# A transformer block on eight cores: the order of the work inside one pipelined step is changed

## The chip, the cores and the metric

One Trainium2 chip, 8 cores. Each core takes 8 of the 64 batch elements and works alone: no core waits for another. The metric is the device time of the slowest core in microseconds (us). The engines are PE (TensorE: matmuls and transposes), DVE (VectorE), ACT (ScalarE), POOL (GpSimd) and SP (SyncE, which here only issues DMAs).

## The reference

For every batch element, x is 256 tokens x 320 features, the context 77 x 192; 20 heads of 16.

```
h1 = ln(x);  x = attn(h1, h1, q1, k1, v1) @ o1 + b + x            # self-attention, 256 keys
h2 = ln(x);  x = attn(h2, context, q2, k2, v2) @ o2 + b + x       # cross-attention, 77 keys
h3 = ln(x);  a, g = split(h3 @ ff_w1 + b);  x = (a * gelu(g)) @ ff_w2 + b + x
attn: softmax(q k^T * dh**-0.5) v, per head;   all in float32
```

## The kernel before, in words

Every float32 operand of the projections is cut into two float16 parts (high and low), and a product is 8 matmuls instead of 3 (`split_passes`). The softmax needs the maximum of each row of scores: the scores are computed once in one orientation for the maxima (`maxima1`, `maxima2`), DVE reduces them (`reduce1`, `reduce2`), the maxima are turned by PE (`max_turn`), copied by ACT (`max_row`), spread by DMA into a row of the query tile (`spread_max`), and the scores are then computed again with the maximum subtracted (`scores1`, `scores2`) and exponentiated (`exps1`, `exps2`, ACT, 128 x 1024 or 77 x 1024 each).

The batch elements go through a software pipeline. Step i works on several at once: self-attention of element i (SELF), projections and maxima of i+1 (QKV), cross-attention of i-1 (CROSS), feed-forward of i-2 (FFN), first normalisation of i+2 (NORM1), storing of i-3 (LAST). Steps 2 to 5 have all of these, and are called steady here; step 6 has no NORM1, step 7 neither NORM1 nor QKV. Steps -2 to 1 fill the pipeline (and prepare the weights), step 8 (`tail_step`) and what follows empty it.

The order of each engine's work is written out by hand, in a `step` function for each engine; nothing is scheduled at run time. An engine that waits holds back all that stands behind it. One step on PE is, in order:

- **attention part** (`attention`): for T = 1 to 9 the self scores of two heads, with the products q and k of the next element (`qk`), the cross maxima (`maxima2`, units 0 to 7, at the T that `MAX2_AT` names) and the values of four heads (`values1`) between them; then for g = 0 to 4 the cross scores and values (`scores2`, `values2`), the transpose of the context (`ctx_turn`), and the keys and values of the context (`kv2`)
- **spread part**: feed-forward tiles 0 and 1 (`ff1`, `ff2`), the reciprocals of the softmax sums repeated over partitions (`spread_rec` of self and of cross), the values of the next element (`values`), the two output projections (`out_proj`) and tile 2
- **tiles part**: tiles 3 to 9 with the self maxima of the next element between them (`maxima1`, at the tile that `MAX_AT` names), the transposes of the second and third normalisation, `q2`, the turn of the self maxima (`max_turn(0)`, at `MT_AT`), the first self scores of the next step (`scores1(0)`), and last the transposes of the first normalisation (`normalised_input`)

A feed-forward tile m is a chain over all engines: `ff1` (PE), `gelu` (ACT), `ff_product` (DVE), `ff_hi` (ACT), `ff_lo` (POOL), `ff2` (PE), and each has two buffers.

PSUM has 8 banks. Banks 0 to 3 are two slots of two banks, which the units of a step (scores, maxima, projections) take in turn (`units_of`, `ring`); a unit waits until the unit before it in its slot has been read. The next step starts at slot 0 again, so in the kernel before the last two units of a step and the first two of the next are: `tr2` in slot 1, `st 0` in slot 0, `st 1` in slot 0, `st 2` in slot 1. Banks 4 and 5 hold the attention values, the feed-forward tiles and the transposes of the first normalisation (`ps_t0`); banks 6 and 7 hold the products of `ff2`, then q and k, the cross maxima and the context.

The layer norm of element i+2 (`layer_norm(0)`: statistics on DVE; `rstd` on POOL; `normalise(0)` on DVE) stands at tiles 8 and 9, after `normalise3`, the last pass of the third normalisation, which is at tile 8 too.

Of the kernel before, what the change touches and what calls it, by code (L numbers as in the profile page):

```python
# [28 lines left out]
P = 128  # L29
# [11 lines left out]
def xattn_block(nc, t, out):  # L41
# [19 lines left out]
    with ctx:  # L61
# [101 lines left out]
        x_loaded, c_loaded = Event("x_loaded", 16), Event("c_loaded", 16)  # L163
# [20 lines left out]
        rec_done = [Event(f"rec_done{a}", 6) for a in range(2)]  # L184
# [20 lines left out]
        MAX2_AT = {3: (0, 1), 4: (2, 3), 5: (4, 5), 6: (6, 7)}  # L205
        MT2_AT, RECIPROCAL_AT = 7, 4

        QK_SELF, QK_CROSS, CTX_AT = {7: 0, 8: 1}, {1: 2, 2: 3, 3: 4}, 3
# [3 lines left out]
        MT_AT, TR2_AT = 8, 9  # L212
# [20 lines left out]
        def units_of(on):  # L233
# [12 lines left out]
            next_step = [(("mt", 0), QKV, mt_row[0], 1), (("v", 0), QKV, v_copied, KT), (("st", 0), QKV, exp_done[0], 1)]  # L246
# [153 lines left out]
        def _(sp):  # L400
            def load_x(e):

                sp.wait_ge(ln_done[0].sem, ln_done[0].at(e - 1))
                sp.wait_ge(xb_done[0].sem, xb_done[0].at(e - 1))
                sp.dma_start(x_in[:], t["x"][e]).then_inc(x_loaded.sem, 16)

# [58 lines left out]
            def step(i):  # L465

                on = streams_of(i)
                if SELF in on:
                    load_ctx(i)
                if i == 0:  # L470
# [19 lines left out]
                if NORM1 in on:  # L490
                    load_x(i + 2)
                if i == 0:
# [11 lines left out]
            sp.dma_start(sel[:], t["c_sel"]).then_inc(sel_loaded.sem, 16)  # L504

# [6 lines left out]
        def _(pool):  # L512
# [35 lines left out]
            def add_bias(k, e):  # L548


                src, dst, bias = ((x_in[:], xb1[:], bias1), (x1[:], xb2[:], bias2), (x2, xb3, bias3))[k]
                if k == 0:
                    pool.wait_ge(x_loaded.sem, x_loaded.at(e))
# [7 lines left out]
                if k < 2:  # L561
                    pool.wait_ge(resid[k].sem, resid[k].at(e - 1))
                else:
# [82 lines left out]
            def step(i):  # L646
# [7 lines left out]
                if FFN in on:  # L654
                    add_bias(2, i - 2)
                tile(0)
# [11 lines left out]
                if QKV in on:  # L668
                    add_bias(0, i + 1)
# [4 lines left out]
                for m in range(6, NM):  # L674
                    tile(m)
                    if m == 8 and NORM1 in on:
                        rstd(0, i + 2)
# [24 lines left out]
        def _(act):  # L702
# [1510 lines left out]
```

## Time and profile before

| | |
|---|---|
| median of 2 runs | 734.2 us (732.08 to 736.32) |
| the profiled execution | 734.28 us |
| its span on core 4, the slowest | 732.7 us |
| spans of the other cores | 718.3 to 727.9 us |
| busy on core 4 | PE 82%, DVE 65%, ACT 42%, POOL 25% |
| steady steps | about 74 us each |

The span runs from the first to the last instruction of a core. The rows below are of core 4. A row of the timeline is: start, duration, engine, line, operation, output<-inputs, shape, count, and in brackets how long the engine had been idle before it and what released it.

### The profile page before, as it was taken

The page shows a single profiled execution, that of the slowest core. Times are in us where ns is not written, and L with a number is a line of the kernel's source. Part 1 is how long each engine was busy: PE and PEld are TensorE (multiplying, and loading weights), DVE is VectorE, ACT ScalarE, POOL GpSimd, SP SyncE. Part 2 cuts the span into 40 slices and gives each one's busy share as a digit, 9 for nine tenths or more (in the row PEclk, how much of TensorE's full clock was granted, in tenths as well). Part 3 has the DMA queues.
Part 4 walks back from the last instruction along what each step waited for, and adds up shares of the span by engine and source line. Part 5 has one row for each costly group of instructions (what it writes and reads, how often), then busy time and mean ns, then how long its engine had stood idle before and what let it go on. Part 6 is the DMA issues. An engine that isn't in the chain of part 4 may idle for free.

```text
span 732.7 us, 17096 instructions; the slowest of 8 cores (718.3 to 732.7 us)
## 1 busy us (share of the span) xinstructions
PE 602.6 (82%) x5754; PEld 424.7 (58%) x5754; DVE 475.8 (65%) x1016; ACT 309.4 (42%) x449; POOL 185.4 (25%) x189
## 2 busy tenths in 40 slices
PE   5754956766489997999799979997999888987887
PEld 5522424444246784677457755775577547865776
DVE  3877776577846786678667876787579545542421
ACT  0244423633455236623653365336633572435232
POOL 4026033105210331033104320432033103320322
PEclk9955866986769998999899999999999799998889
DMA  8831121050104010311032103210320020001000
GB/s 244 288 124 40 47 39 34 20 101 13 41 7 94 17 46 25 89 23 47 25 79 31 47 24 79 33 47 24 68 43 29 24 43 14 28 20 24 2 19 18
DMA packets 35891, 37.69 MB, mean 51 GB/s; under 512 B 10728, under 2 KB 31760, under 8 KB 35296
## 3 DMA queue, kind: packets, MB, share of 16 engines
q1 hardware_dynamic: 33408, 26.94, 15.0%
q10 hardware_dynamic: 2400, 9.67, 4.1%
q8 instruction: 49, 0.80, 0.5%
q14 instruction: 34, 0.28, 0.1%
HBM read 14.21 MB, written 2.62 MB: 23 GB/s over the span
## 4 chain that ended last, share of the span: by engine, by line
PE 61%; DVE 15%; issue 9%; ACT 6%; DMA 5%; POOL 2%; SPq 1%; ACTq 1%; DVEq 1%; POOLq 0%
PE ps L1066 35%; PE ps L1292 7%; PE ps L1195 6%; DVE m_q L1838 3%; PE ps L1158 2%; PE ps L1117 2%; ACT probs L824 2%; PE ps L1059 2%; PE ps L1139 2%; DMA probs<-in_v 2%; PE ps L1207 2%; PE ps L1169 2%; DVE rec L1862 1%; DVE rec_part L1859 1%; DMA q<-m_row 1%
## 5 line engine op out<-in xcount | busy, mean ns | idle before, releaser
L1066 PE MATMUL ps<-ah,w 128*128 128x256 f16 x960 | 157.8, 278 | 3.9 <-DVE ah L1763 2.3
L593 POOL TENSOR_TENSOR ff_l<-ff_g,ff_h 128x256 fp32r<-128x256 f32 x80 | 60.7, 758 | 313.3 <-ACT ff_h L860 313.0
L1066 PEld LDWEIGHTS ps<-ah,w 128*128 128x128 f16 x960 | 95.4, 99 | 26.6 <-issue 13.0
L824 ACT ACTIVATE probs<-ps,sc 128x1024 f32<-128x1024 f32 x80 | 85.8, 1111 | 59.1 <-PE ps L1158 58.9
L1838 DVE TENSOR_REDUCE m_q<-ps 128x4 f32<-128x1024 f32 x80 | 94.8, 1216 | 9.8 <-PE ps L1117 9.4
L1066 PE MATMUL ps<-al,w 128*128 128x256 f16 x320 | 89.0, 278 | 0.0
L850 ACT ACTIVATE ff_g<-ps,cvec,sc 128x256 f32<-128x256 f32 x80 | 45.0, 563 | 98.7 <-PE ps L1066 95.2
L1889 DVE SCALAR_TENSOR_TENSOR ff_g<-ps,cvec,ff_g 128x256 f32<-128x256 f32 x80 | 38.5, 481 | 56.5 <-ACT ff_g L850 54.0
L860 ACT ACTIVATE ff_h<-ff_g 128x256 fp32r<-128x256 f32 x80 | 33.3, 416 | 98.4 <-DVE ff_g L1889 90.5
L1292 PE MATMUL ps<-w_h,ff_h 128*128 128x320 f32 x160 | 56.7, 354 | 10.5 <-POOL ff_l L593 10.5
L1798 DVE COPY o_raw<-ps 128x256 f32<-128x256 f32 x80 | 33.2, 421 | 41.5 <-PE ps L1195 26.7
L833 ACT ACTIVATE probs<-ps,sc 77x1024 f32<-77x1024 f32 x40 | 44.4, 1110 | 26.8 <-PE ps L1169 26.5
L1195 PE MATMUL ps<-probs,v 128*32 128x256 f32 x640 | 50.9, 442 | 2.3 <-ACT probs L824 0.9
L1158 PE MATMUL ps<-q,k 64*128 64x256 f16 x320 | 36.0, 319 | 18.1 <-ACT probs L824 13.0
L1292 PE MATMUL ps<-w_h,ff_l 128*128 128x320 f32 x160 | 50.1, 313 | 0.0
L1292 PE MATMUL ps<-w_l,ff_h 128*128 128x320 f32 x160 | 49.9, 312 | 0.0
L1117 PE MATMUL ps<-k,q 63*128 63x256 f16 x320 | 33.4, 305 | 16.2 <-DVE m_q L1838 15.3
L1847 DVE TENSOR_REDUCE m_q<-ps 128x6 f32<-128x462 f32 (+1 forms) x64 | 32.8, 554 | 14.6 <-PE ps L1139 14.3
L579 POOL TENSOR_TENSOR o_l<-o_c,o_h 128x512 f16<-128x512 f32 x16 | 18.7, 1170 | 78.3 <-ACT o_h L840 78.3
L1292 PEld LDWEIGHTS ps<-w_h,ff_h 128*128 128x128 f32 x160 | 30.8, 192 | 13.2 <-issue 12.4
L1066 PE MATMUL ps<-ah,wqkv_h 128*128 128x256 f16 x120 | 34.5, 287 | 4.7 <-DVE qk_l L1776 2.3
L1773 DVE TENSOR_SCALAR qk_h<-ps,cvec 128x256 f16<-128x256 f32 x40 | 19.3, 482 | 28.1 <-PE ps L1066 28.1
(179 smaller groups left out, 1236.9 us busy)
## 6 DMA issues: line engine op xcount, KB each, us to landing
w<-in_w ACTq DMA_DIRECT2D x3, 1152.0 KB, 23.8
o_c<-o_raw SPq DMA_DIRECT2D x16, 192.0 KB, 3.7
x_in<-in_x SPq DMA_DIRECT2D x8, 320.0 KB, 2.9
out<-late SPq DMA_DIRECT2D x8, 320.0 KB, 2.2
q<-qk_h SPq DMA_DIRECT2D x16, 128.0 KB, 2.6
o_c<-o_raw SPq DMA_DIRECT2D x16, 128.0 KB, 3.8
q<-q_h SPq DMA_DIRECT2D x16, 128.0 KB, 2.1
k<-qk_h SPq DMA_DIRECT2D x14, 128.0 KB, 2.1
```

The source lines that it names most:

```text
L593: nc.gpsimd.tensor_tensor(ff_l[:, m % 2], ff_g[:, m % 2], ff_h[:, m % 2].bitcast(f32), ALU.subtract).then_inc(ffl_done.sem, 1)
L824: nc.scalar.activation(probs[:, T % NP, :], flat[s][:, :], ACT.Exp, scale=sc[:, E1:E1 + 1]).then_inc(exp_done[0].sem, 1)
L833: nc.scalar.activation(probs[0:J, g, :], flat[s][0:J, :], ACT.Exp, scale=sc[0:J, E2:E2 + 1]).then_inc(exp_done[1].sem, 1)
L850: nc.scalar.activation(ff_g[:, m % 2], ps_ff1[m % 2][:, N:2 * N], ACT.Gelu, scale=sc[:, D3:D3 + 1], bias=cvec[:, C_W1 + NM + m:C_W1 + NM + ...
L860: nc.scalar.activation(ff_h[:, m % 2], ff_g[:, m % 2], ACT.Copy).then_inc(ffh_done.sem, 1)
L1066: last = mm(dst, lhs, rhs, start=(n == 0), stop=(n == len(pairs) - 1))
L1117: last = mm(flat[s][:, (2 * h + q) * N:(2 * h + q + 1) * N], q4[64 * h:64 * h + 63, n, q * P:(q + 1) * P], k4[64 * h:64 * h + 63, n, :], s ...
L1158: last = mm(flat[s][:, (2 * h + k) * N:(2 * h + k + 1) * N], k4[64 * h:64 * h + 64, T, k * P:(k + 1) * P], q4[64 * h:64 * h + 64, T, :], s ...
L1195: last = mm(dst[32 * r:32 * r + 32, 0:N], v1[:, k, 4 * g + r, :], probs[:, T % NP, (2 * h + k) * N:(2 * h + k + 1) * N], start=(k == 0), s ...
L1292: last = mm(ps_f2[q][:, 0:D], lhs, rhs, start=(m == 0 and n == 0), stop=(m == NM - 1 and n == 2))
L1838: V.tensor_reduce(m_q[0][:, :, n, :], flat[s].rearrange("p (g k) -> p g k", k=N), AX.X, ALU.max, negate=True).then_inc(max_red.sem, 1)
L1889: V.scalar_tensor_tensor(ff_g[:, m % 2], ps_ff1[m % 2][:, 0:N], cvec[:, C_W1 + m:C_W1 + m + 1], ff_g[:, m % 2], ALU.add, ALU.mult).then_in ...
```

## The change

- **First normalisation into the attention part.** `layer_norm(0, i+2)` on DVE goes from tile 8 to g = 0 of the cross-attention, its two halves of the subtraction and multiplication (`normalise_x`) to g = 2 and 3, and `rstd(0)` on POOL to the start of the step. Since x is then read early, the residual gets its own copy: x is loaded a second time, straight into `xb1` (`load_xb`), and the bias is added in place. `load_x` moves to the start of SP's step. The transposes of x stay last on PE.
- **Cross maxima one per block.** `MAX2_AT` starts at T = 1 and has one unit at T = 2 to 5, instead of two at T = 3 to 6. DVE takes `tr_lo_part(0)` after the first two reductions. `max_row(1)` goes ahead of the exponential of T = 7.
- **Context early.** `ctx_turn` and `ct_parts` go from g = 3 to T = 3, in a bank of the attention values.
- **Slots apart.** `mt` gets slot 1, `tr2` slot 0, `st 0` slot 1: the first scores of the next step (`st 1`, slot 0) don't share one with `st 0`.
- **Third normalisation earlier.** `normalise3` goes from tile 8 to tile 6 on DVE; its transposes (`TR2_AT`) from after tile 9 to before it.
- **Feed-forward tile at the spread.** `ff1(2)` goes from after `out_proj(0)` to before `spread_rec(1)`; `ff2(0)` stays behind `out_proj(0)`. `gelu(2)` on ACT goes ahead of `out_hi_part(1)`, `tile(2)` on DVE ahead of `out_norm(1)`.
- **Reciprocals.** The cut of the reciprocals in three parts takes five writes instead of six.
- `add_bias(0)` on POOL goes from tile 3 to tile 6.

```diff
-        MAX2_AT = {3: (0, 1), 4: (2, 3), 5: (4, 5), 6: (6, 7)}
+        MAX2_AT = {1: (0, 1), 2: (2,), 3: (3,), 4: (4,), 5: (5,), 6: (6, 7)}
+        NORM_AT = {0: None, 2: 0, 3: 1}
-        MT_AT, TR2_AT = 8, 9
+        MT_AT, TR2_AT = 8, 8
-                turn = [(("mt", 0), QKV, mt_row[0], 1)] if key == MT_AT else []
+                turn = [(("mt", 0), QKV, mt_row[0], 1, 1)] if key == MT_AT else []
-                    units += [(("tr", 2), CROSS, tr_lo[2], 1)]
-                    units += [(("st", 0), QKV, exp_done[0], 1)]
+                    units += [(("tr", 2), CROSS, tr_lo[2], 1, 0)]
+                    units += [(("st", 0), QKV, exp_done[0], 1, 1)]
...
# SP
+            def load_xb(e):
+                sp.wait_ge(resid[0].sem, resid[0].at(e - 1))
+                sp.dma_start(xb1[:], t["x"][e]).then_inc(xb_loaded.sem, 16)
...
# POOL, step
                 if FFN in on:
                     add_bias(2, i - 2)
+                if NORM1 in on:
+                    rstd(0, i + 2)
...
# ACT, exps
+                    if T == MT2_AT and CROSS in on:
+                        max_row(1, i - 1, ps_f2[1])
                     if SELF in on and T:
                         exps1(T, i, tab["st", T][0])
-                    if T == MT2_AT and CROSS in on:
-                        max_row(1, i - 1, ps_f2[1])
...
# PE, attention and step
+                    if SELF in on and T == CTX_AT:
+                        ctx_turn(i, take_pv(0, 1, i, on, bank_of))
...
                     values(i + 1, take(tab, ("v", 0), i))
+                if FFN in on:
+                    ff1(2, i - 2, bank_of)
                 if CROSS in on:
                     spread_rec(1, i - 1, take(tab, ("rb", 1), i))
                 if SELF in on:
                     out_proj(0, i, take(tab, ("oproj", 0), i))
-                tile(2)
+                if FFN in on:
+                    ff2(0, i - 2, on)
...
# DVE, attention
+                    if g in NORM_AT and NORM1 in on and FFN in on:
+                        if g == 0:
+                            layer_norm(0, i + 2)
+                        else:
+                            normalise_x(NORM_AT[g], i + 2)
...
# DVE, reciprocal
-                for k in range(3):
-                    dve.wait_ge(rec_done[a].sem, rec_done[a].at(e, 2 * k + 1))
-                    V.tensor_copy(rec_part[a][:, k, :], rec[a][:]).then_inc(rec_done[a].sem, 1)
-                    if k < 2:
...
+                V.tensor_copy(hi, rec[a][:]).then_inc(rec_done[a].sem, 1)
+                V.tensor_tensor(mid, rec[a][:], hi, ALU.subtract).then_inc(rec_done[a].sem, 1)
+                V.tensor_tensor(rec[a][:], rec[a][:], hi, ALU.subtract).then_inc(rec_done[a].sem, 1)
+                V.tensor_tensor(lo, rec[a][:], mid, ALU.subtract).then_inc(rec_done[a].sem, 1)
...
# DVE, step
                 tile(1)
+                tile(2)
                 if CROSS in on:
                     out_norm(1, i - 1, tab["rb", 1][0])
...
-                    if m == 8 and CROSS in on:
+                    if m == 6 and CROSS in on:
                         normalise3(i - 1)
-                    if m == 8 and NORM1 in on:
-                        layer_norm(0, i + 2)
-                    if m == 9 and NORM1 in on:
-                        normalise(0, i + 2, i)
```

## Rows read from the trace of the kernel before

**Rows 1.** Span and mean granted TensorE clock, by core.

```profile
core 2: 718.3 us, clock 0.921
...
core 4: 732.7 us, clock 0.891
```

**Rows 2.** Busy time by stretch: stretch, length, busy us of each engine, granted clock, DMA.

```profile
426.57:454.36 27.79, 22.96 (x292) 13.11 (x293) 17.83 (x42) 18.51 (x21) 1.55 (x1) 1.00 0.24 58
352.11:380.96 28.85, 25.34 (x292) 13.93 (x293) 17.92 (x42) 18.51 (x21) 1.55 (x1) 0.88 0.21 56
...
573.60:599.95 26.35, 20.96 (x247) 10.27 (x247) 11.79 (x27) 17.84 (x20) 1.55 (x1) 0.81 0.14 30
454.36:467.77 13.41, 12.76 (x163) 10.66 (x159) 9.77 (x25) 5.65 (x10) 5.15 (x6) 1.00 0.33 58
394.37:420.38 26.01, 25.38 (x220) 20.08 (x219) 22.41 (x38) 7.89 (x16) 8.78 (x10) 1.00 0.11 32
```

**Rows 3.** Timeline, PE, from the turn of the self maxima into the next step.

```profile
420.38 0.38 PE L1148 MATMUL ps<-vecs,m_q 128*20 128x128 f32 x2
...
423.23 0.82 PE L1059 MATMUL ps<-vecs,xhat 128*128 128x128 f32 x6
...
426.57 0.39 PE L1292 MATMUL ps<-w_h,ff_h 128*128 128x320 f32 x1 [1.33 <-POOL ff_l L593]
...
428.80 0.61 PE L1158 MATMUL ps<-q,k 64*128 64x256 f16 x8 [0.44 <-ACT probs L824]
430.66 0.39 PE L1158 MATMUL ps<-q,k 64*128 64x256 f16 x4 [1.25 <-ACT probs L824]
```

**Rows 4.** Timeline, DVE, tiles 7 and 8 and the first normalisation.

```profile
417.48 2.34 DVE L1838 TENSOR_REDUCE m_q<-ps 128x4 f32<-128x1024 f32 x2
...
420.96 1.87 DVE L1737 SCALAR_TENSOR_TENSOR xhat<-xhat,rs,late 128x320 f32<-128x320 f32 x4
422.75 0.87 DVE L1704 BATCH_NORM_STATS2 stats<-x_in 128x6 f32<-128x320 f32 x2
```

**Rows 5.** The page's groups, the chain of a feed-forward tile: busy, mean ns | idle before.

```profile
L593 POOL TENSOR_TENSOR ff_l<-ff_g,ff_h 128x256 fp32r<-128x256 f32 x80 | 60.7, 758 | 313.3 <-ACT ff_h L860 313.0
...
L850 ACT ACTIVATE ff_g<-ps,cvec,sc 128x256 f32<-128x256 f32 x80 | 45.0, 563 | 98.7 <-PE ps L1066 95.2
L1889 DVE SCALAR_TENSOR_TENSOR ff_g<-ps,cvec,ff_g 128x256 f32<-128x256 f32 x80 | 38.5, 481 | 56.5 <-ACT ff_g L850 54.0
L860 ACT ACTIVATE ff_h<-ff_g 128x256 fp32r<-128x256 f32 x80 | 33.3, 416 | 98.4 <-DVE ff_g L1889 90.5
```

**Rows 6.** Timeline, ACT, the second exponential of the next step.

```profile
429.40 1.11 ACT L824 ACTIVATE probs<-ps,sc 128x1024 f32<-128x1024 f32 x1
```

**Rows 7.** Timeline, PE, the wait for the context's parts.

```profile
452.25 0.20 PE L1066 MATMUL ps<-ct_h,wkv_h 128*128 128x77 f16 x1 [0.72 <-DVE ct_h L1819]
```

**Rows 8.** Timeline, the cross output's chain: PE, then POOL's last part, then PE.

```profile
388.51 1.21 PE L1066 MATMUL ps<-rec_part,sel 80*128 80x64 bf16 x36 [0.66 <-DVE rec_part L1859]
...
393.28 0.68 POOL L582 TENSOR_TENSOR o_h<-o_c,o_h 64x256 f16<-64x256 f32 x1
...
394.37 0.31 PE L1066 MATMUL ps<-wo_h,o_h 128*128 128x320 f16 x1
```

**Rows 9.** Timeline, the cross reciprocals on DVE and what POOL does meanwhile.

```profile
385.97 0.22 DVE L1862 TENSOR_TENSOR rec<-rec,rec_part 80x64 f32<-80x64 f32 x1
...
386.59 0.99 DVE L1862 TENSOR_TENSOR rec<-rec,rec_part 80x64 f32<-80x64 f32 x1
...
386.31 1.19 POOL L579 TENSOR_TENSOR o_l<-o_c,o_h 128x512 f16<-128x512 f32 x1 [0.56 <-ACT o_h L840]
```

**Rows 10.** Timeline, PE, step 7.

```profile
591.58 0.41 PE L1169 MATMUL ps<-q,k 64*77 64x256 f16 x4 [1.51 <-DMA q<-m_row]
...
607.49 2.08 PE L1066 MATMUL ps<-rec_part,sel 80*128 80x64 bf16 x36 [2.82 <-DVE rec_part L1859]
...
614.92 0.31 PE L1066 MATMUL ps<-wo_h,o_h 128*128 128x320 f16 x1
```

More of the change, by code:

```diff
@@ L183, in xattn_block @@
         den_spread = [Event(f"den_spread{a}", 16) for a in range(2)]
-        rec_done = [Event(f"rec_done{a}", 6) for a in range(2)]
+        rec_done = [Event(f"rec_done{a}", 5) for a in range(2)]
         rb_done = [Event(f"rb_done{a}", 1) for a in range(2)]
@@ L469, in step @@
                     load_ctx(i)
+                if NORM1 in on and FFN in on:
+                    load_x(i + 2)
                 if i == 0:
@@ L489, in step @@
                     spread_k2(i)
-                if NORM1 in on:
+                if NORM1 in on and FFN not in on:
                     load_x(i + 2)
+                if SELF in on and QKV in on:
+                    load_xb(i + 1)
                 if i == 0:
@@ L504, in _ @@
             sp.dma_start(sel[:], t["c_sel"]).then_inc(sel_loaded.sem, 16)
+            load_xb(0)
             sp.wait_ge(filled.sem, filled.at(0))
@@ L667, in step @@
                     rstd(2, i - 1)
-                if QKV in on:
-                    add_bias(0, i + 1)
                 tile(4)
@@ L673, in step @@
                     add_bias(1, i)
-                for m in range(6, NM):
+                tile(6)
+                if QKV in on:
+                    add_bias(0, i + 1)
+                for m in range(7, NM):
                     tile(m)
-                    if m == 8 and NORM1 in on:
-                        rstd(0, i + 2)
             def tail_step(i):
@@ L946, in step @@
                     ff_hi(1, i - 2)
+                    gelu(2, i - 2)
                 if CROSS in on:
@@ L949, in step @@
                 for m in range(2, NM):
-                    if FFN in on:
+                    if FFN in on and m > 2:
                         gelu(m, i - 2)
@@ L1228, in out_proj, with ctx_turn @@
                 last.then_inc(oproj_done[a].sem, 1)
[L1230 to L1235 removed]
+            def ctx_turn(e, bank):
                 pe.wait_ge(c_loaded.sem, c_loaded.at(e))
                 for c in range(2):
[L1238 removed]
+                    last = nc.tensor.transpose(bank[:, c * J:(c + 1) * J], c_in[:, c * P:(c + 1) * P],
                                                ident[0:J, 0:J])
@@ L1321, in attention @@
                         qk(qk_at(on)[1][g], i + 1, on)
-                    if g == CTX_AT and SELF in on:
-                        ctx_turn(i, on)
                     if g >= 1 and CROSS in on:
@@ L1739, in normalise3, with normalise_x @@
                 last.then_inc(ln_done[2].sem, 1)
+            def normalise_x(q, e):
+                if q == 0:
+                    dve.wait_ge(ln_rstd[0].sem, ln_rstd[0].at(e))
+                    dve.wait_ge(tr_done[0].sem, tr_done[0].at(e - 1))
+                for c0, c1, r0 in HAT_COLUMNS:
+                    last = V.tensor_scalar(xhat0[:, q, c0:c1], x_in[:, q, r0:r0 + c1 - c0], mv[0][:, q, 0:1],
+                                           rs[0][:, q:q + 1], ALU.subtract, ALU.mult)
+                if q == KT - 1:
+                    last.then_inc(ln_done[0].sem, 1)
             def normalise(k, e, i):
@@ L1851, in reciprocal @@
             def reciprocal(a, e):
+                hi, mid, lo = (rec_part[a][:, k, :] for k in range(3))
                 dve.wait_ge(den_spread[a].sem, den_spread[a].at(e))
@@ L1907, in attention @@
                 for T in range(NT):
-                    if QKV in on and T == 0:
+                    if QKV in on and CROSS not in on and T == 0:
                         tr_lo_part(0, i + 1, ps_t0)
@@ L1914, in attention @@
                             reduce2(u, i - 1, ps_f2)
+                    if QKV in on and CROSS in on and T == 1:
+                        tr_lo_part(0, i + 1, ps_t0)
                     if T in qk_at(on)[0] and QKV in on:
                         qk_parts(qk_at(on)[0][T], i + 1)
+                    if SELF in on and T == CTX_AT:
+                        ct_parts(i, pv_bank(0, 1))
                     if SELF in on and T % 2 and T > 1:
                         out_copy(0, T // 2 - 1, i, pv_bank(0, T // 2 - 1))
-                if SELF in on and CROSS not in on:
-                    ct_parts(i)
                 if SELF in on:
@@ L2067, in step @@
                     layer_norm(1, i)
-                tile(2)
                 if SELF in on:
```

47 lines of the change are left out of this document (17 added, 30 removed).

## The prediction, made before the changed kernel ran

> **What bounds the kernel now.** The order of the views matters here, since the kernel is a long pipeline. First the spans and clocks of the cores [rows 1]: core 4 is 14 us longer than core 2 and its granted clock is lower, 0.891 against 0.921, with the same program; so what a step costs has to be read in a stretch with a known clock. Then the chain of waits and the timeline of a steady step, to find the anchors at which PE passes from one part to the next, and last the busy time of the four stretches between these anchors [rows 2]. The reader is to see two things there. From `out_proj(1)` to the turn of the maxima PE is busy for 25.38 of 26.01 us: this is bound by PE. From the last `ff2` of one step to the first `ff1` of the next, at full clock, it is busy for 22.96 of 27.79 us; from that `ff1` to `out_proj(1)` for 12.76 of 13.41. The fourth stretch, from the turn of the maxima to the last `ff2`, takes 6.19 us with a wait of 1.33 in it [rows 3]. The idle time of a step is thus 7.4 us, 4.8 of it in the attention part. The four stretches add up to 73.4 us, and where the clock falls in the attention part the step is 1.06 us longer (28.85 against 27.79 us at a mean granted clock of 0.88 [rows 2]).
>
> The idle time has owners. At the end of the step PE waits 1.33 us for POOL's part of tile 9, then 0.44 and 1.25 us for exponentials [rows 3]; before `kv2` 0.72 us for the context's parts [rows 7]; before `spread_rec(1)` 0.66 us for the reciprocals [rows 8]. The change aims at all of them. I walk PE through a changed step by these durations, a part at a time, and let it wait where its input is not there.
>
> **1. The turn of the self maxima: +1.45 us.** `normalise3` (1.87 us) now stands between the reductions of tiles 6 and 7. DVE ends its last two reductions at 419.82 us (417.48 and 2.34) [rows 4], and was without a pause from 409.8 to there; PE turns the maxima at 420.38 [rows 3]. DVE was thus 0.56 us ahead, 0.4 after the passing of a semaphore, and 1.87 us in front of these reductions can't be hidden by that: they end at 421.69, the turn is at 421.83. What would hide it is an idle DVE before tile 6, and there is none. Bounds: 0 if DVE catches up, 1.87 if the 0.4 is not there.
>
> **2. From the turn to the last `ff2`: -0.46 us in a steady step, +0.6 in step 6.** The stretch takes 6.19 us now (420.38 to 426.57 [rows 3]). The chain of tile 9 from the end of `ff1(9)` to `ff2(9)` is gelu, product, high part, low part: 0.56 + 0.48 + 0.42 + 0.76 us [rows 5] and five handovers of about 0.16, some 3.03 us. In the new order the transposes (0.57 us of PE's time, the copy behind them on ACT 0.8) are ahead of `ff1(9)`; behind it are only `ff2(7)`, `ff2(8)` and the first scores, 2.1 us. PE waits 0.9 us. The wait of 1.33 us [rows 3] had the statistics (0.87 us and more [rows 4]) and `rstd` in its chain, which are gone. The turn, the transposes, `ff1(9)`, 2.1 and 0.9 us make 5.73. In step 6, which has no normalisation to remove, the same stretch is 5.14 us now and gets longer.
>
> **3. The attention part: -2.5 us, and about -3 where the clock falls now.** ACT no longer has the copy of the third transposes (0.79 us) before its table load, but `ff1(9)` is later, and the first exponential starts some 0.3 us after `ff2(9)` as against 1.0; the second can't start before the transposes of x are copied, 2.75 us after `ff2(9)` (2.83 now: 429.40 less 426.57 [rows 3, 6]). `st 1` needs no exponential any more, so the 0.44 us goes, and the maxima units fill what was 1.25 us. The new order puts a wait in too: the context's turn needs DVE's `tr_lo_part(0)`, which stands behind two reductions and the output (some 0.4 us). Up to the fourth `values1` I gain only 1.1 us relative to `ff2(9)`. Then `max_row(1)`, which now goes ahead of the exponential of T = 7, brings the row of maxima 0.7 us sooner (0.3 us of waiting gone). The context's turn in the bank of q and k (0.2) and the wait of 0.72 [rows 7] are gone, the last scores start sooner behind it. Sum: 27.8 becomes 25.3. The two ends: only the named waits of 0.44 and 0.72 go, -1.2; all idle time goes, -4.8.
>
> What the first normalisation costs there: two statistics, the aggregation, two pairs of `normalise_x`, about 3.3 us on DVE. It is busy for 17.83 of 27.79 us there [rows 2] and gets to 21 of 25.3. Queued behind it are q and k's parts and the copies that free the value banks. By my walk each is ready 0.4 us or more before PE takes it, except the copy of the fourth cross values before `ff1(0)`: +0.15, counted. If the cover is gone it costs PE up to 1 us. `rstd` on POOL stands behind `add_bias(2)`, long before.
>
> **4. The spread part: +1.2 us.** `ff1(2)` (1.76 us) covers the wait of 0.66 us [rows 8]. But it covered something where it was. From the start of `spread_rec(1)` to the end of POOL's low part (`out_norm`, `out_hi_part`, `out_lo`) it is 388.51 to 393.96, and PE started `out_proj(1)` at 394.37 [rows 8]: the cover of `spread_rec`, `out_proj(0)`, `ff1(2)`, `ff2(0)` was 5.86 us for a chain of 5.6. Without `ff1(2)` it is 4.2, so PE waits 1.4 us. DVE also takes the product of tile 2 ahead of `out_norm(1)`, and its gelu stands behind `ff_hi(1)`: 0.3 more. +1.4 +0.3 -0.66 and the 0.15 above make 1.2. Bounds: -0.66 if the chain were shorter by 2 us, for which no row speaks; +2 if the reciprocals are late too.
>
> The port that DVE and POOL share matters there. A subtraction of the reciprocals takes 0.22 us alone and 0.99 while POOL is in `out_lo` [rows 9]. The change makes it three subtractions where there were two. I put one of them under `out_lo(0)`, which ends the reciprocals 0.6 us before PE is there. The Trainium skill ("SBUF — State Buffer", section "Who interferes with whom") says that a DVE instruction with two SBUF inputs and a GpSimd one that reads SBUF exclude each other, whichever starts first. The trace agrees, 0.99 against 0.22; by that rule a second subtraction under `out_lo` would make the sum 0.2 to 0.4 us more per step.
>
> **5. SP and the transfers: 0 in a step.** `load_x` now stands ahead of the store and of the row of maxima; it is one issue of SP, and its data is needed 15 us later. `load_xb` waits for the first residual, which is there about when SP arrives; behind it is the spread of `q2`, 14 us later. The second load of x in the prologue adds 320 KB behind a full queue: between 0 and 1.3 us (320 KB at the 250 GB/s that the page shows in its first slices), taken as 0.3, as it comes last of its queue. `add_bias(0)` fills an idle POOL in tile 6.
>
> **6. Step 7 and the filling steps.** Step 7 has no q and k to fill the attention part; PE is busy there for 20.96 of 26.35 us at a granted clock of 0.81, and waits 1.51 us for the row of maxima [rows 2, 10]. ACT has 14 exponentials and the row, 16 us, behind the first 2.75: with the row sooner and the units spread I get 21.3 to 23 us, -4.5 taken. Before `spread_rec(1)` PE waits 2.82 us and a bit [rows 10], which `ff1(2)` now fills; from there to `out_proj(1)` is 7.43 us, of which the chain needs 5.75: -1.7. Bounds for the step: -2.8 (one wait and `ff1(2)` alone) to -8. Step 2 enters with slots already apart: attention -1.8. The attention parts of steps 0 and 1 gain about 1 together.
>
> **The sum.** Steps 3, 4, 5: +1.45 -0.46 -2.5 +1.2 = -0.3, with half a us for the clock -0.8 each, -2.4. Step 2: +0.4. Step 6, whose attention part has the fallen clock now: +1.45 +0.6 -3.0 +1.2 = +0.25. Step 7: -6.2. Filling -1.0 +0.3 = -0.7. Together -8.6. The profiled execution took 734.28 us (span 732.7), 0.1 from the median: 725.7, **726 us**, 1.1% less.
>
> **The rivals.**
> (a) The two new waits don't appear: DVE catches up before tile 6, and POOL's part is there for `out_proj(1)`. For it speaks that a busy DVE has 22.4 of 26 us only [rows 2]; against it the unbroken run of DVE and the row of 394.37. 2.7 us in five steps: 712.
> (b) DVE becomes the bound of the attention's start. It now has output, two reductions, `tr_lo_part`, two more, the context's three parts and the first copy in one run, some 7.5 us, and PE needs the last of them at about 7.5 us after `ff2(9)`. If it is late by 2.5 us, nothing is gained in five steps (+12.5), and the new waits draw the clock down: the slow stretch is 1.06 us longer [rows 2], twice a step, +10.6. 749. It decides from a run of 10 us instead of 7.5. The fall of the clock behind idle time is in the rows (1.33, 0.44 and 1.25 us of waiting, then 0.88 [rows 2, 3]). The Trainium skill ("TensorE: Matmul & The Clock Gate", section "HAM oscillation — how this bites in real kernels") tells that waits repeated in every round of a loop can halve the clock in every round. The trace agrees in three of the four steady entries of core 4; by that rule in all of them, the sum would be 1 to 3 us more.
> (c) The reordering does nothing for the attention part except the 1.2 us of the named waits, as ACT is what really paces it: 1.3 us worse in six steps, and 3 less in step 7: 736.
>
> **How the numbers follow.** The forecast has 0.62, (a) 0.2, (b) 0.06, (c) 0.12. Each term of the forecast has about 0.8 us of play in five steps, and they add to some 6 us on either side: 719 to 733 alone. (a) and (c) are both reached by the range, 710 to 740. Faster by over 2%, which is about what a measurement of this kernel can tell from no change, means under 719.5: most of (a) and a tenth of the forecast, 0.26. Slower by over 2% means over 748.9: (b) and some bad luck, 0.06. Within: 0.68.
>
> **What would show it.** In the changed profile: the wait of PE before the turn of the maxima in place of that before the second maxima product (about 1.4 us, released by DVE's reductions); a wait of 1.4 to 1.7 us before `out_proj(1)` released by POOL; no wait before `spread_rec(1)` and `kv2`; about 1 us before `ff2(9)`; a full-clock attention stretch of 25.3 us. If the first two are missing I am wrong towards (a), if the attention stretch is over 26.5 us towards (b) or (c).

## The result

The changed kernel takes **740.8 us** (median of 11 runs, 739.9 to 741.9) against 733.5 for the kernel before on the same chip: a ratio of **1.012, 95% interval 1.009 to 1.014**. It is slower, 0.8 us outside the range and on the other side of the forecast of 726. Its profiled execution took 741.55 us, with a span of 740.0 us. Some runs, of the kernel before too, had the cores of one die slowed down as a whole, and the ratios leave these out.

Spans and granted clocks, to be read beside [rows 1]:

```profile
core 2: 740.0 us, clock 0.892
...
core 5: 734.5 us, clock 0.903
```

The cores are now 5.5 us apart instead of 14.4. Between these two executions the median core went from 724.4 to 737.5 us, by 13 us; the slowest, which is the time, by only 7. (In the later lots the median core of the kernel before is at 726 us, which makes it 11.) Stretches of core 2, beside those of [rows 2], columns as there: the attention parts of steps 5, 4 and 7, the spread part of step 5, the tiles of step 4, and the end of step 4, from the turn of the self maxima to `ff2(9)`:

```profile
431.38:458.44 27.06, 24.28 (x293) 13.48 (x293) 17.95 (x45) 18.11 (x21) 2.23 (x2) 0.94 0.21 50
353.91:382.07 28.16, 25.32 (x293) 13.78 (x293) 18.42 (x47) 18.11 (x21) 2.24 (x2) 0.88 0.21 52
...
584.85:608.57 23.72, 20.03 (x247) 10.29 (x247) 10.92 (x26) 17.40 (x20) 1.54 (x1) 0.86 0.15 34
458.44:472.63 14.19, 12.75 (x162) 10.79 (x159) 9.65 (x25) 6.07 (x11) 5.12 (x6) 1.00 0.38 75
396.25:424.26 28.01, 25.55 (x219) 20.04 (x219) 24.12 (x44) 7.37 (x15) 8.72 (x10) 1.00 0.09 29
424.26:431.38 7.12, 4.91 (x41) 4.18 (x41) 1.74 (x4) 3.42 (x6) 1.45 (x2) 1.00 0.18 60
```

PE is busy for as long as before in the spread part (12.75 us) and the tiles (25.55); what grew is its idle time. The waits, on PE's timeline of the same core, beside [rows 3, 8]:

```profile
424.26 0.38 PE L1158 MATMUL ps<-vecs,m_q 128*20 128x128 f32 x2 [1.47 <-DVE m_q L1857]
...
428.78 0.39 PE L1168 MATMUL ps<-q,k 64*128 64x256 f16 x4
431.38 0.39 PE L1298 MATMUL ps<-w_h,ff_h 128*128 128x320 f32 x1 [2.21 <-POOL ff_l L604]
...
434.06 0.39 PE L1149 MATMUL ps<-k,q 63*128 63x77 f16 x10 [0.58 <-DVE late L1915]
...
435.39 0.30 PE L1149 MATMUL ps<-k,q 63*128 63x77 f16 x4 [0.65 <-DVE m_q L1866]
...
437.08 0.33 PE L1246 MATMUL ps<-vecs,c_in 77*128 77x77 f32 x2 [0.77 <-DVE ah L1782]
...
472.63 0.30 PE L1079 MATMUL ps<-wo_h,o_h 128*128 128x320 f16 x1 [1.44 <-POOL o_h L593]
```

The two new waits that the forecast put in are there, 1.47 us before the turn of the maxima and 1.44 before `out_proj(1)`. The wait before `ff2(9)` is 2.21 us where 0.9 was forecast. What it waits for is read on ACT and DVE. ACT, around tile 9:

```profile
427.18 0.81 ACT L788 ACTIVATE ah<-ps 128x768 f16<-128x768 f32 x1 [1.71 <-PE ps L1079]
427.89 0.56 ACT L862 ACTIVATE ff_g<-ps,cvec,sc 128x256 f32<-128x256 f32 x1
429.89 0.42 ACT L872 ACTIVATE ff_h<-ff_g 128x256 fp32r<-128x256 f32 x1 [1.44 <-DVE ff_g L1908]
...
440.33 2.12 ACT L836 ACTIVATE probs<-ps,sc 128x1024 f32<-128x1024 f32 x2 [3.02 <-PE ps L1168]
```

DVE, from the reductions of tile 6 to the product of tile 9, beside [rows 4]:

```profile
417.07 2.34 DVE L1857 TENSOR_REDUCE m_q<-ps 128x4 f32<-128x1024 f32 x2
419.33 2.02 DVE L1745 SCALAR_TENSOR_TENSOR xhat<-xhat,rs,late 128x320 f32<-128x320 f32 x4
...
421.66 2.34 DVE L1857 TENSOR_REDUCE m_q<-ps 128x4 f32<-128x1024 f32 x2
...
428.09 0.69 DVE L1780 TENSOR_TENSOR al<-ps,ah 128x512 f16<-128x512 f32 x1 [3.70 <-ACT ah L788]
428.80 0.43 DVE L1782 TENSOR_TENSOR ah<-ps,ah 64x256 f16<-64x256 f32 x1
429.26 0.48 DVE L1908 SCALAR_TENSOR_TENSOR ff_g<-ps,cvec,ff_g 128x256 f32<-128x256 f32 x1
```

The copy of the third transposes (L788) waits 1.71 us, and not for the transposes, which end at 425.34: it writes `ah[2]`, the input of `ff1`, which `ff1(9)` of the element before is still reading (`act.wait_ge(ff1_done.sem, ff1_done.at(e - 1))`). Before, it stood behind `gelu(9)` and the wait cost nothing. Now `gelu(9)` stands behind it, and on DVE the product of tile 9 stands behind the copy's low parts.

The table has the medians over all cores of the stretches of four steps, 3 to 6, counted from the last `ff2` of step 2 to that of step 6, in us. (Step 6 has no first normalisation; its end is 5.14 us before and 7.12 after.) The granted clock is at its lower level (1.2 GHz) for a few microseconds of the attention part in some steps and not in others, so that part has two values, with the number of stretches in each. Stretches that lie under a granted clock of 0.81, of which more below, are left out. The stretches with a fall are not all alike: before, 11 have a mean granted clock of 0.94 and 9 of 0.88; after, 18 have 0.94, 6 have 0.88 and 8 have 0.82.

| kernel | attention, 2.4 GHz throughout | attention with a fall | spread | tiles | end (turn to `ff2(9)`) | step |
|---|---|---|---|---|---|---|
| before | 27.32 (12) | 28.71 (20) | 13.41 | 26.03 | 6.19 | 73.94 |
| after | none | 27.06 (32) | 14.19 | 27.85 | 7.12 | 76.34 |
| u_tr2 | 25.66 (8) | 27.24 (18) | 14.19 | 27.93 | 5.42 | 74.46 |
| u_copy9 | 25.64 (4) | 27.27 (24) | 14.19 | 27.92 | 6.12 | 75.33 |
| u_tr2_n3 | none | 27.75 (26) | 14.19 | 26.28 | 5.42 | 73.55 |
| u_ff | none | 27.89 (26) | 12.62 | 27.92 | 7.12 | 75.45 |
| u_max2 | none | 29.17 (32) | 14.19 | 27.85 | 7.12 | 78.35 |
| u_fill | 25.74 (10) | 27.15 (16) | 14.19 | 27.90 | 7.12 | 76.12 |
| b_ff | 27.25 (8) | 28.57 (24) | 14.44 | 26.01 | 6.19 | 75.2 |
| u_all3 | 25.72 (6) | 27.24 (24) | 12.62 | 26.29 | 5.41 | 71.28 |
| all3_slots | 25.78 (5) | 27.26 (27) | 12.62 | 26.16 | 5.28 | 71.33 |
| all3_noln | 25.97 (4) | 27.53 (28) | 12.62 | 26.04 | 6.19 | 72.28 |
| all3_max2 | 27.16 (6) | 28.06 (26) | 12.62 | 26.16 | 5.28 | 72.27 |
| all3_fill | 25.63 (32) | none | 12.62 | 26.16 | 5.28 | 69.75 |

Averaged over all its stretches the attention part takes 28.26 us before and 27.43 after.

### The profile page after: what moved, and what is told of

The parts are those of the page before. It is cut to its first block, busy times and chain, and to the rows that moved or that the text cites. A ratio compares the mean times of both kernels' runs of the same rounds, so it can differ in the third digit from the quotient of the medians.

```text
span 740.0 us, 17044 instructions; the slowest of 8 cores (734.5 to 740.0 us)
## 1 busy us (share of the span) xinstructions
PE 602.6 (81%) x5754; PEld 424.9 (57%) x5754; DVE 465.8 (63%) x1000; ACT 310.5 (42%) x449; POOL 183.1 (25%) x189
## 4 chain that ended last, share of the span: by engine, by line
PE 61%; DVE 14%; issue 8%; ACT 5%; DMA 5%; POOL 3%; SPq 2%; ACTq 1%; DVEq 0%; POOLq 0%
PE ps L1079 34%; PE ps L1207 6%; PE ps L1298 6%; DVE m_q L1857 3%; PE ps L1219 2%; PE ps L1168 2%; PE ps L1128 2%; PE ps L1072 2%; DMA probs<-in_v 2%; PE ps L1179 2%; PE ps L1149 2%; DMA probs<-in_w 1%; DVE xhat L1745 1%; POOL o_l L590 1%; DVE m_q L1866 1%
## 5 line engine op out<-in xcount | busy, mean ns | idle before, releaser
L604 POOL TENSOR_TENSOR ff_l<-ff_g,ff_h 128x256 fp32r<-128x256 f32 x80 | 58.8, 735 | 264.8 <-ACT ff_h L872 264.6
L1079 PEld LDWEIGHTS ps<-ah,w 128*128 128x128 f16 x960 | 95.6, 100 | 26.9 <-issue 13.3
L1207 PE MATMUL ps<-probs,v 128*32 128x256 f32 x640 | 52.9, 457 | 2.4 <-ACT probs L836 1.2
L1168 PE MATMUL ps<-q,k 64*128 64x256 f16 x320 | 39.6, 320 | 7.5 <-DMA q<-m_row 5.6
L557 POOL TENSOR_TENSOR rs<-ve,halfneg 128x2 f32<-128x2 f32 x24 | 16.7, 698 | 107.4 <-DVE ve L1722 107.4
L788 ACT ACTIVATE ah<-ps 128x768 f16<-128x768 f32 x24 | 19.4, 810 | 45.3 <-PE ps L1072 35.3
```

What stands on the lines that cost most here:

```text
L604: nc.gpsimd.tensor_tensor(ff_l[:, m % 2], ff_g[:, m % 2], ff_h[:, m % 2].bitcast(f32), ALU.subtract).then_inc(ffl_done.sem, 1)
L1079: last = mm(dst, lhs, rhs, start=(n == 0), stop=(n == len(pairs) - 1))
L1168: last = mm(flat[s][:, (2 * h + k) * N:(2 * h + k + 1) * N], k4[64 * h:64 * h + 64, T, k * P:(k + 1) * P], q4[64 * h:64 * h + 64, T, :], s ...
L1207: last = mm(dst[32 * r:32 * r + 32, 0:N], v1[:, k, 4 * g + r, :], probs[:, T % NP, (2 * h + k) * N:(2 * h + k + 1) * N], start=(k == 0), s ...
```

## The experiments

Ratios are to the kernel before on the same chip. The kernels ran in three lots: u_tr2, u_tr2_n3, u_ff and u_max2; then u_copy9, u_fill, b_ff and u_all3 on the same chip; then the kernels whose names begin with all3 on another. A time is compared only within a lot.

The totals of six kernels of the first two lots need a warning. In their profiles some pairs of cores (0 and 1, 2 and 3, and so on) have a granted clock of 0.81 for most of the time from 207 to 328 us of their span, and other cores of the same execution don't. u_all3, core 0 and then core 2:

```profile
210.00:280.00 70.00, 69.35 (x619) 48.47 (x612) 46.84 (x100) 27.79 (x44) 16.05 (x19) 0.81 0.18 47
210.00:280.00 70.00, 66.08 (x716) 47.88 (x708) 52.98 (x114) 34.15 (x52) 17.79 (x20) 1.00 0.21 52
```

| kernel | cores with it: spans, us | cores without it |
|---|---|---|
| u_tr2 | six: 732.7 to 734.8 | two: 719.4, 727.1 |
| u_tr2_n3 | six: 727.0 to 732.8 | two: 715.5, 717.9 |
| u_ff | six: 739.7 to 748.4 | two: 728.6, 730.9 |
| u_copy9 | four: 739.4 to 740.8 | four: 724.1 to 732.1 |
| u_fill | six: 740.8 to 749.0 | two: 736.5, 736.8 |
| u_all3 | two: 721.2, 722.0 | six: 702.9 to 711.9 |

The profiles of before, after, b_ff, u_max2 and the third lot don't have it. Since the time is that of the slowest core, the totals of these six carry 8 to 17 us of it (the slowest core with it less the slowest without), and their ratios say little about their edits; the stretches and the cores without it do. Whether the kernels or the chip bring it about is not shown: the kernel before has cores over 737 us on that chip too, but only in ten of 36 executions. The expectations of the third lot start from u_all3's ratio of 0.989 and so are all some 0.02 too high; its kernels are compared with all3_slots here.

**u_tr2**: the third transposes and what follows them back to tile 9, the rest as after.

```diff
-        MT_AT, TR2_AT = 8, 8
+        MT_AT, TR2_AT = 8, 9
```

> The changed kernel, with the transposes of the third normalisation back behind tile 9 (normalise3 stays at tile 6, slots as changed). Theory A (the buffer): the copy of these transposes on ACT overwrites the input that ff1(9) still reads, so at tile 8 it only gets in front of gelu(9) and delays ff2(9) by some 1.3 us in each of steps 2 to 7; undone, 741 becomes 733 to 735 and the wait of 2.2 us before the last ff2 falls to about 1 or less. Theory B (the attention part sets the pace, the first exponentials start from the copy of x's transposes and the output anyway): 739 to 741.

738.9 us, 1.008 (1.004 to 1.012), between the two forecasts for this run; over all its executions the cores with a mean granted clock of 0.89 or more took 718 to 727 us, where the cores of after take 731 to 740, though on another chip. The end of the step is 5.42 us instead of 7.12. ACT, core 2, where `gelu(9)` is now ahead of the copy:

```profile
429.07 0.56 ACT L862 ACTIVATE ff_g<-ps,cvec,sc 128x256 f32<-128x256 f32 x1 [1.41 <-PE ps L1079]
430.43 0.42 ACT L872 ACTIVATE ff_h<-ff_g 128x256 fp32r<-128x256 f32 x1 [0.80 <-DVE ff_g L1908]
430.76 0.79 ACT L788 ACTIVATE ah<-ps 128x768 f16<-128x768 f32 x1
```

PE's wait before `ff2(9)` in the same kernel is 0.54 us.

**u_copy9** separates the order of PE from the order of ACT and DVE: PE's work is that of after, and the copy and its low parts stand behind tile 9's.

```diff
-                    if m == TR2_AT and CROSS in on:
+                    if m == 9 and CROSS in on:
```

(in ACT's and in DVE's step.)

> The changed kernel, PE's order as changed (transposes ahead of ff1(9)), but the copy of these transposes on ACT and its low part on DVE stand behind tile 9. Theory A, that it is the wait of this copy for ff1(9) in front of gelu(9) that delays ff2(9): the stretch from the turn to the last ff2 goes from 7.12 to 5.7 us and the wait before ff2(9) from 2.21 to 0.9, in all 731 to 735. If instead the place of the transposes on PE costs: 7.1 us and 740 to 742.

PE's timeline, core 2:

```profile
436.98 0.39 PE L1298 MATMUL ps<-w_h,ff_h 128*128 128x320 f32 x1 [1.20 <-POOL ff_l L604]
```

The wait is 0.92 to 1.28 us in steps 4 to 6, the end 6.12. So 1.0 of the 1.7 us that u_tr2 wins back is the copy ahead of `gelu(9)`, and 0.7 is PE's own order; the 0.57 us of transposes that no longer cover the chain fit that. As a whole it ran 744.0, 1.012 (1.004 to 1.021), over both forecasts and no better than after. That is the clock of 0.81: the four cores with it reach the `ff2(9)` of step 2 at 280.1 to 281.2 us, the four without at 272.0 to 275.4, and those of after at 274.2 to 277.9.

**u_tr2_n3**: as u_tr2, and `normalise3` back at tile 8.

```diff
-                    if m == 6 and CROSS in on:
+                    if m == 8 and CROSS in on:
```

> The changed kernel, with the transposes of the third normalisation back behind tile 9 and normalise3 back at tile 8. Theory A: the wait of 1.46 us before the turn of the maxima (released by DVE's reductions) and the longer wait before the last ff2 both go, some 3 us in each of five steps: 725 to 729, under the kernel before. Theory B: within 3 us of 741.

733.4, 0.990 (0.981 to 0.999), over the 725 to 729 expected; in its one execution in which no core shows the longer span it took 720.4. The tiles fall from 27.93 to 26.28, 1.65 us, and the wait before the turn is gone. All 26 attention parts counted have the fall of the clock, against 18 of 26 in u_tr2, though there is one wait less.

**u_ff**: tile 2 back behind `out_proj(0)` on all engines, the rest as after.

```diff
-                if FFN in on:
-                    ff1(2, i - 2, bank_of)
...
-                if FFN in on:
-                    ff2(0, i - 2, on)
+                tile(2)
```

(PE's part; ACT and DVE alike.)

> The changed kernel, with feed-forward tile 2 back behind the self output projection on all engines. Theory A: the wait of 1.44 us before the cross output projection goes and 0 to 0.7 us comes back before spread_rec(1): -0.8 us in five steps, +1.7 in step 7, so 738 to 740. If it covers more than it costs: 742 to 745.

The spread part falls from 14.19 to 12.62 us, with no wait before `out_proj(1)`. The step falls by 0.9 only, as the clock falls for longer in the attention part (a median of 27.89 us against 27.06, with 8 of 26 stretches at 0.94). As a whole it took 750.4, 1.021 (1.015 to 1.027), over both forecasts: in its profile six cores have the clock of 0.81, and reach the `ff2(9)` of step 2 at 280.7 to 283.7 us, the other two at 272.4 and 274.5.

**b_ff**: the move of tile 2 alone, made to the kernel before (PE's part).

```diff
+                if FFN in on:
+                    ff1(2, i - 2, bank_of)
...
-                tile(2)
+                if FFN in on:
+                    ff2(0, i - 2, on)
```

> The kernel before, with only feed-forward tile 2 moved ahead of spread_rec(1). Theory A: the wait before spread_rec(1) (0.66 us) goes and one of 1.4 us before the cross output projection comes, the spread part goes from 13.41 to 14.2 us in five steps and gets 1.7 us shorter in step 7: +2 us, a ratio of 1.000 to 1.006. If the tile covers more than it costs: 0.990 to 0.997.

732.6, 1.000 (0.998 to 1.003), with a spread part 1.03 us longer (13.41 to 14.44) and a wait of 1.68 us before `out_proj(1)`. Over the executions in the ratio the median core went from 726.2 to 728.0 us; the slowest stayed (730.9 and 731.0).

**u_all3**: after with the three moves undone, tile 2 back as in u_ff, and

```diff
-        MT_AT, TR2_AT = 8, 8
+        MT_AT, TR2_AT = 8, 9
...
-                    if m == 6 and CROSS in on:
+                    if m == 8 and CROSS in on:
```

> The changed kernel with three parts undone together: the transposes of the third normalisation behind tile 9, normalise3 at tile 8, feed-forward tile 2 behind the self output projection. Theory A (these three are what costs; the attention part gained): the stretches are 26 to 27 us (attention), 12.6 (spread, as without the tile's move alone), 26.2 (tiles), 5.2 to 5.5 (end), 70.5 to 71.5 a step against 73.4 to 74.7 before, and 718 to 726 in all, a ratio of 0.98 to 0.99. Theory B (the attention part is no better): 73 us a step and 731 to 737.

727.5, **0.989** (0.983 to 0.996), with cores at a mean granted clock under 0.89 in every execution; the others, at 702 to 712 us, lie where those of all3_slots do (702 to 709). The step is 71.28 us. The three edits are additive: 76.34 less 1.57 (spread), 1.65 (tiles) and 1.70 (end) is 71.42.

**u_max2**: cross maxima in twos, and `tr_lo_part(0)` at T = 0, the rest as after.

```diff
-        MAX2_AT = {1: (0, 1), 2: (2,), 3: (3,), 4: (4,), 5: (5,), 6: (6, 7)}
+        MAX2_AT = {3: (0, 1), 4: (2, 3), 5: (4, 5), 6: (6, 7)}
```

> The changed kernel, with the cross maxima at T = 3 to 6 in twos again and DVE's tr_lo_part(0) first. Theory A: the attention part is no worse than before by them, so 740 to 743. Theory B: the units at T = 1 and 2 wait for the output and for DVE and starve ACT of scores (its wait of 3.0 us for st 4), which is what eats the gain of the attention part: 733 to 737.

750.6, 1.025 (1.021 to 1.029), over both forecasts, and without the clock of 0.81. The attention part is 29.17 us against 27.06: the two edits together are worth 2.1. At a mean granted clock of 0.94 it is 27.91 (4 stretches) against 27.00 (18), so 0.9 of it is order; in the rest the clock is lower for longer, at a mean of 0.89 or less in 28 of 32 stretches against 14.

**u_fill**: the matmuls of `scores1(0)` are issued five times, to the same result, from step 2 on. They stand ahead of the wait of 2.21 us, at 428.78 in the rows of after.

```diff
-                for k in range(KT):
+                for k in [k for _ in range(5 if T == 0 and e > 2 else 1) for k in range(KT)]:
```

> The changed kernel, with the four matmuls of the first scores (st 0) issued five times instead of once in steps 2 to 6: 1.3 us more of work for PE inside its wait of 2.2 us before the last ff2, same result. If the waits around the step's end draw TensorE's clock to 1.2 GHz in the attention part: that part goes from 27 to 28.2 us to about 26 in most steps, in all 734 to 738. If the clock does not depend on them: no step shorter, 740 to 743.

The attention part runs at full clock in 10 of the 26 stretches counted, against 0 of 32. The end is 7.12 us as in after, with a wait of 1.33 in it: the added matmuls cost nothing. The total, 750.3 or 1.023 (1.015 to 1.031), is over both forecasts too and has the clock of 0.81 on six cores; the two without it, at 736.5 and 736.8 us, are no slower than those of after. That answers half: 16 of 26 still have the fall.

**all3_fill**: u_all3 with the self scores of T = 1 issued twice, of T = 2 and 3 three times, at the waits of 0.5 to 0.8 us. **all3_slots** ran beside it: u_all3 with the slots of the ring joined as before, and shows what the rest does:

```diff
-                turn = [(("mt", 0), QKV, mt_row[0], 1, 1)] if key == MT_AT else []
+                turn = [(("mt", 0), QKV, mt_row[0], 1, 0)] if key == MT_AT else []
...
-                    units += [(("tr", 2), CROSS, tr_lo[2], 1, 0)]
-                    units += [(("st", 0), QKV, exp_done[0], 1, 1)]
+                    units += [(("tr", 2), CROSS, tr_lo[2], 1, 1)]
+                    units += [(("st", 0), QKV, exp_done[0], 1, 0)]
```

all3_fill's own edit:

```diff
-                for k in range(KT):
+                times = {1: 2, 2: 3, 3: 3}.get(T, 1) if e > 2 else 1
+                for k in [k for _ in range(times) for k in range(KT)]:
```

> The kernel with three parts undone (ratio 0.989), with the matmuls of the self scores of T = 1 issued twice and of T = 2 and 3 three times, 1.6 us of work for PE inside the waits for the output, the reductions and the context's bank at the start of the attention part; same result. If these waits draw TensorE's clock down: the attention part is 25.7 us, the value of its full-clock steps, in most steps instead of in 6 of 30, and the ratio 0.980 to 0.985. If the clock does not depend on them: 27.2 us in most steps or more, and 0.989 to 0.995.

> The kernel with three parts undone, with the slots of the last units of a step as before (mt and st 0 in slot 0, tr2 in slot 1), so that st 1 waits for the first exponential again. If the slots matter: the attention part 0.4 to 1 us longer, ratio 0.992 to 0.997. If the table load and the copy of x's transposes set the start anyway: no change, 0.988 to 0.991.

all3_fill took **706.8 us, 0.965** (0.960 to 0.969), the shortest of all; all3_slots 710.4, 0.968 (0.964 to 0.972). These two intervals overlap; what separates the kernels is the step. They differ in the slots too, but u_all3, which has all3_fill's slots, has the fall in 24 of 30 stretches. The stretches of a step in both, core 2. all3_slots, attention and spread:

```profile
410.60:437.75 27.15, 24.34 (x292) 13.48 (x292) 18.79 (x47) 18.66 (x21) 2.23 (x2) 0.94 0.21 50
437.75:450.38 12.63, 12.63 (x162) 10.70 (x159) 9.41 (x25) 5.65 (x10) 5.12 (x6) 1.00 0.41 81
```

all3_fill, the same:

```profile
410.48:436.09 25.61, 23.86 (x312) 14.12 (x313) 18.70 (x47) 18.70 (x21) 2.23 (x2) 1.00 0.22 58
436.09:448.71 12.62, 12.62 (x162) 10.71 (x158) 9.40 (x25) 5.65 (x10) 5.12 (x6) 1.00 0.37 81
```

20 matmuls more, and the stretch is 1.54 us shorter, at a granted clock of 1.00 instead of 0.94. What became of the waits at the start of the attention part, all3_slots:

```profile
412.89 0.40 PE L1167 MATMUL ps<-q,k 64*128 64x256 f16 x4 [0.52 <-ACT probs L836]
414.67 0.30 PE L1148 MATMUL ps<-k,q 63*128 63x77 f16 x4 [0.65 <-DVE m_q L1862]
416.36 0.38 PE L1245 MATMUL ps<-vecs,c_in 77*128 77x77 f32 x2 [0.77 <-DVE ah L1778]
```

all3_fill:

```profile
413.13 0.46 PE L1148 MATMUL ps<-k,q 63*128 63x77 f16 x12 [0.33 <-issue]
...
414.46 0.30 PE L1148 MATMUL ps<-k,q 63*128 63x77 f16 x4 [0.20 <-DVE m_q L1863]
...
416.15 0.33 PE L1246 MATMUL ps<-vecs,c_in 77*128 77x77 f32 x2 [0.52 <-DVE ah L1779]
```

The clock stayed up in all 32 stretches, in all3_slots in 5. The total gained less than the steps did (4 x 1.58 = 6.3 us against 3.6), as some of it is lost again later: four cores of all3_fill have a spread part of 14.2 us in step 7, where all of all3_slots have 12.6, and what comes after is 2.1 us longer in the mean. Joined slots make no difference in the step (71.33 against 71.28 us).

**all3_noln** has the first normalisation back at tiles 8 and 9 (x still loaded twice), **all3_max2** the cross maxima in twos, with the diff of u_max2; both on u_all3. The one of all3_noln, DVE:

```diff
+                    if m == 8 and NORM1 in on:
+                        layer_norm(0, i + 2)
+                    if m == 9 and NORM1 in on:
+                        normalise(0, i + 2, i)
```

> The kernel with three parts undone, with the first normalisation (statistics, rstd, normalise) back at tiles 8 and 9; x is still loaded twice. If the early normalisation is worth what the end of the step shows (wait for POOL of 1.33 us): the end goes from 5.4 to 6.2 us or more, the attention part stays within 0.3 us, the ratio is 0.993 to 0.998. If it only moves DVE's work: 0.988 to 0.991.

> The kernel with three parts undone, with the cross maxima at T = 3 to 6 in twos again. If the maxima one per block carry the attention part's gain: it gets 1.5 us longer (27.2 to 28.7, as in the changed kernel), the ratio is 0.997 to 1.003. If slots, context and row of maxima carry it: 0.989 to 0.993.

all3_noln: 718.3, 0.978 (0.972 to 0.984), 7.9 us over all3_slots. The end is 6.19 us, just that of before, against 5.28, and the attention part is not shorter without the normalisation but 0.2 us longer. all3_max2: 716.3, 0.977 (0.973 to 0.981). Its attention part is 27.16 us at full clock, against 25.78 and the 27.32 of before. The spread part of step 7 has the late fall here too, 14.25 us on all cores.

## Why the prediction was wrong, point by point

Two steps of the prediction failed: the end of the step, where the wait of a copy for its buffer was left out, and the attention part with the clock. The means over all cores of steps 3 to 6, in us (the forecast's +0.6 for the end of step 6 and -3.0 for its attention part are in it):

| part | forecast | measured |
|---|---|---|
| tiles, to the turn | +1.45 | +1.68 |
| end, turn to `ff2(9)` | -0.2 | +1.20 |
| attention, with the clock | -3.0 | -0.83 |
| spread | +1.2 | +0.78 |
| step | -0.5 | +2.83 |

- **1. The turn of the self maxima, +1.45 us: right.** The wait is 1.47 us, with `normalise3` (2.02 us) between the two pairs of reductions. By the medians the tiles grew by 1.82; 0.37 lies elsewhere in them. u_tr2_n3 takes 1.65 back.
- **2. From the turn to the last `ff2`, -0.46, and +0.6 in step 6: this step failed.** It grew by 0.93, and by 1.98 in step 6, an error of 1.4 us in each. The text counted "the copy behind them on ACT 0.8" as done ahead of `ff1(9)`, from its length and the place of its input. It didn't ask when its output tile comes free. u_copy9 has the copy out of the way: its end is 6.12 us where the forecast adds up to 5.73, and its wait 0.9 to 1.3. So 1.0 us of the error is the copy, and 0.4 is a chain sized too short.
- **3. The attention part, -2.5: too much, and with the clock the other step that failed.** At full clock it is 25.6 to 25.8 us in the kernels that keep this attention part and reach that clock, where 25.3 was forecast. But the 27.79 us it was to come down from [rows 2] is the longest of the twelve full-clock stretches before; their median is 27.32. So the gain is 1.6, 0.5 of the miss is the base, and 0.4 is waits. The start has waits of 0.58, 0.65, 0.77 and 0.24 us, 2.2 together, where I had put in 0.4: PE waits for DVE's output, a maxima reduction and the parts of the transposes in turn, and ACT is idle for 3.02 us ahead of the exponential of T = 4. That is the beginning of rival (b); the rest of (b) isn't there. The gain that there is comes from the maxima units and the place of `tr_lo_part(0)`: all3_max2, with these undone, is at 27.16, so slots, context and the order of `max_row` together leave 0.2.
- **The clock: wrong sign.** I took half a us per step as a gain. The fall came in 32 of 32 stretches against 20, and the attention part gained 0.83 us in the mean where it gains 1.6 at full clock: the clock cost 0.8. At like clock the gain is 1.5 (28.49 to 27.00 at 0.94) and 1.0 (29.12 to 28.13 at 0.88). The prediction set the waits of 1.33, 0.44 and 1.25 us [rows 3] beside the granted clock of 0.88 [rows 2], but they stand ahead of the stretch at 1.00; PE has the same three waits at 352.11, ahead of the one at 0.88. These waits alone don't tell the two apart. The Trainium skill ("TensorE: Matmul & The Clock Gate", section "HAM oscillation — how this bites in real kernels") says that waits repeated in every round can halve the clock in every round. The runs agree: with extra matmuls at the waits of 0.5 to 0.8 us the fall is in no stretch of 32, without them in 27. Which wait sets it off was not found: u_tr2, with `ff2(9)`'s wait cut from 2.21 to 0.54, still has it in 18 of 26, and u_tr2_n3, with the wait before the turn gone as well, in 26 of 26.
- **4. The spread part, +1.2: right in kind, 0.4 too high.** The sum is 1.44 - 0.66 = 0.78, as the trace has it; the 0.3 for DVE's order isn't there, nor the 0.15 before `ff1(0)`. One subtraction of the reciprocals is stretched while POOL is in `out_lo`, to 1.11 us as against 0.22, and hidden.
- **5. Transfers, 0: right**; x lands in 3.2 and 2.9 us, and nothing in the steps waits for it.
- **6. Step 7, -6.2, and the filling, -0.7: mis-sized.** I worked from core 4 [rows 2, 10], where the clock had fallen in step 7's spread part; five of eight cores have 13.4 us there, not 15.0. In the mean over the cores the attention and spread parts of step 7 went from 25.4 and 14.0 to 23.7 and 12.8, -2.9 in all. The mechanism shows:

```profile
600.18 0.41 PE L1179 MATMUL ps<-q,k 64*77 64x256 f16 x4 [0.30 <-DMA q<-m_row]
...
615.30 1.21 PE L1079 MATMUL ps<-rec_part,sel 80*128 80x64 bf16 x36 [0.27 <-DVE rec_part L1882]
621.40 0.30 PE L1079 MATMUL ps<-wo_h,o_h 128*128 128x320 f16 x1 [1.82 <-POOL o_h L593]
```

  The row's wait fell from 1.51 to 0.30 us and that of the reciprocals from 2.82 to 0.27, but `out_proj(1)` got one of 1.82.

The whole span, in the mean over the cores: +1.9 up to the `ff2(9)` of step 2, +11.3 in the four steps, -2.9 in step 7's two stretches, +2.9 in what comes after them: +13.3. The filling and the emptying steps have tiles with the new waits too, and I had given them nothing for these. The cores of u_all3 without the clock of 0.81 reach the `ff2(9)` of step 2 at 268 to 271 us, those of after at 274 to 278; this fits, on another chip.

That only 7.4 of the 13 us are in the measured time wasn't in the prediction: the time is that of the slowest core, and the kernel before had more between its slowest core and the mean. Core 4 was 8.6 us over it: 3.5 up to the `ff2(9)` of step 2, 1.2 in the four steps, 1.9 in step 7's two stretches and 2.0 after them. Core 2 of after is 2.6 us over its mean, 2.2 of them up to the `ff2(9)` of step 2.

**What is good in the change**, measured on all3_slots: the first normalisation moved, -0.9 us a step; one maxima unit per block, with the place of `tr_lo_part(0)` that goes with it, -1.4 at full clock. What is bad: tile 2 at the spread +1.57, `normalise3` at tile 6 +1.65, the transposes ahead of `ff1(9)` +1.70, each with its undoing run. With these three undone, and the slots joined, the rest is a gain: 710.4 us, 0.968. Context early, the order of T = 7, the reciprocals and the place of `add_bias(0)` were not tried alone, nor which waits of the start suffice to bring the clock down.

## What to carry to other kernels

When an instruction moves up, ask two things of it: when its inputs are there, and when its output buffer is free; the second is in no wait of the old profile, as it cost nothing in the old place. Then name what stands behind it on its engine. Take the base of a gain from all stretches of its kind, not from one: here that alone was 0.5 us a step. On several cores, take terms from the median core as well as the slowest, and say which one sets the time after the change.

## What the runs showed of the hardware

Adding work to the bottleneck engine made a stretch shorter: 20 repeated matmuls in waits of 0.5 to 0.8 us raised the granted clock of the stretch from 0.94 to 1.00 and took 1.5 us off it, and the clock stayed up in all 32 stretches. In the changed kernel the opposite happened without anyone touching the clock: the fall that 20 of 32 stretches had became one of all 32. By which of its new waits is not shown. And it can move: with these steps at full clock, half the cores had a fall in step 7's spread part (14.2 us instead of 12.6), where all3_slots has none.

A granted clock can differ between cores that run the same program side by side: in u_all3 cores 0 and 1 had 0.81 from 210 to 280 us and core 2 had 1.00, and their spans are 9 to 19 us longer than those of the other six. The time of the slowest core then says more about the clock than about the edit; the spans and clocks of all cores, read first, show it.
